# Attention on eight cores: scores and output products issued back to back, transposes and output products one slot later

**Trace summary.** One profiled execution on the slowest core, in us unless ns is written; L12 is line 12 of the kernel. 1 busy time (PEld: TensorE's weight loads), 2 busy tenths in 40 slices (PEclk: granted clock), 3 DMA queues, 4 the chain that ended last, 5 costly groups with the idle time before them and its releaser, 6 DMA issues.

```text
span 444.5 us, 13598 instructions; the slowest of 8 cores (440.3 to 444.5 us)
## 1 busy us (share of the span) xinstructions
PE 426.8 (96%) x4846; PEld 361.5 (81%) x4846; DVE 359.3 (81%) x819; ACT 296.5 (67%) x1251; POOL 302.8 (68%) x581
## 2 busy tenths in 40 slices
PE   8879999999999999999999999999999999999965
PEld 8767888888888888888888888888888888777754
DVE  1999888888898888888888888888788888766652
ACT  4214767767776776777677767766766776677771
POOL 4924877777777787777767777777777686666650
PEclk9999999999999999999999999999999999999996
DMA  6436567657666657567656766666665554555551
GB/s 166 119 87 133 129 157 168 179 131 195 160 166 175 170 153 185 141 159 184 175 124 183 182 173 145 165 169 169 157 174 156 160 133 120 138 146 147 149 150 73
DMA packets 106997, 68.28 MB, mean 154 GB/s; under 512 B 73905, under 2 KB 90546, under 8 KB 106930
## 3 DMA queue, kind: packets, MB, share of 16 engines
q1 hardware_dynamic: 106930, 67.41, 59.5%
HBM read 17.04 MB, written 16.78 MB: 76 GB/s over the span
## 4 chain that ended last, share of the span: by engine, by line
PE 83%; DVE 8%; POOL 3%; ACT 2%; DMA 1%; SPq 1%; issue 1%; POOLq 0%; DVEq 0%
PE o_bank L508 15%; PE s_banks L483 13%; PE t_bank L495 12%; PE vru_banks L469 10%; PE qk_bank L458 6%; PE qk_bank L459 6%; PE qk_bank L460 6%; PE vru_banks L471 6%; PE vru_banks L470 6%; POOL attn L247 3%; DVE vr L347 3%; PE t_bank L446 2%; ACT attn L289 2%; DVE xsum L339 1%; DVE qk L331 1%; DMA out<-o_sb 1%
## 5 line engine op out<-in xcount | busy, mean ns | idle before, releaser
L247 POOL TENSOR_SCALAR attn<-attn,row_inv,unary 128x128 f32<-128x128 f32 x504 | 219.9, 451 | 116.6 <-DVE row_inv L366 116.0
L289 ACT ACTIVATE attn<-s_banks,neg_max 128x128 f32<-128x128 f32 x472 | 169.0, 383 | 55.6 <-DVE neg_max L360 55.6
L283 ACT COPY attn_t<-t_bank 128x512 f32<-128x512 f32 x128 | 75.8, 592 | 60.9 <-PE t_bank L495 60.1
L289 ACT ACTIVATION_READ_ACCUMULATOR attn<-s_banks,neg_max 128x1 f32 x472 | 104.0, 220 | 0.0
L347 DVE TENSOR_TENSOR vr<-vru_banks,bvru 128x512 f32<-128x512 f32 x120 | 82.2, 685 | 13.4 <-PE vru_banks L471 13.4
L236 POOL TENSOR_TENSOR x_lo<-x_in,x_hi 128x512 fp32r<-128x512 f32 x64 | 81.8, 1283 | 13.7 <-ACT x_hi L279 13.7
L331 DVE TENSOR_TENSOR qk<-qk_bank,offset 128x512 f32<-128x512 f32 x128 | 87.6, 684 | 1.7 <-PE qk_bank L460 1.5
L360 DVE TENSOR_REDUCE neg_max<-s_banks 128x4 f32<-128x512 f32 x118 | 75.9, 684 | 14.7 <-PE s_banks L483 14.7
L495 PE MATMUL t_bank<-ident,attn 128*128 128x128 f32 x512 | 78.8, 277 | 7.8 <-POOL attn L247 3.7
L469 PE MATMUL vru_banks<-wvru_hi,x_lo 128*128 128x258 f32 x240 | 79.9, 333 | 4.8 <-DVE u_logit L353 4.7
L495 PEld LDWEIGHTS t_bank<-ident,attn 128*128 128x128 f32 x512 | 62.3, 142 | 26.5 <-POOL attn L247 8.7
(11 more groups left out here) (58 smaller groups left out, 420.1 us busy)
## 6 DMA issues: line engine op xcount, KB each, us to landing
x_in<-x SPq DMA_DIRECT2D x64, 256.0 KB, 3.3
qk<-qk SPq DMA_DIRECT2D x128, 128.0 KB, 3.2
v<-vr SPq DMA_DIRECT2D x256, 64.0 KB, 2.4
out<-o_sb SPq DMA_DIRECT2D x64, 256.0 KB, 3.3
wvru<-w_vru SPq DMA_DIRECT2D x1, 129.0 KB, 2.5
wqk<-w_qk SPq DMA_DIRECT2D x1, 128.0 KB, 5.4
b_row<-b_vru SPq DMA_DIRECT2D x1, 1.0 KB
bqk<-b_qk SPq DMA_DIRECT2D x1, 2.0 KB, 5.5
```

The costliest lines, as they stand in the source:

```text
L247: last = nc.gpsimd.tensor_scalar(attn[:, c % ATTN_RING, g, b, :], attn[:, c % ATTN_RING, g, b, :], row_inv[:, c % 2, g, b:b + 1], unary[:, ...
L289: last = nc.scalar.activation(attn[:, c % ATTN_RING, g, b, :], score_banks(c)[:, g * BANK + b * N:g * BANK + (b + 1) * N], ACT.Exp, bias=n ...
```

**Old kernel.**

| what | value |
|---|---|
| time, median of 3 runs | 447.47 us (447.19 to 448.95) |
| profiled execution: its time, its span on the slowest core | 446.27 us, 444.5 us |
| spans of the 8 cores | 440.3 to 444.5 us |
| PE busy | 426.8 us (96%) |
| weight loads (PEld) busy | 361.5 us (81%) |
| DVE, POOL, ACT busy | 359.3 (81%), 302.8 (68%), 296.5 us (67%) |
| chain that ended last | PE 83%, DVE 8%, POOL 3%, ACT 2% |
| mean granted TensorE clock, per core | 0.992 to 1.000 |

**Task.**

```python
unary = softmax(x @ unary_w.T + unary_b, axis=tokens)            # one weight per head and token
query, key, value = (x @ w.T + b for q, k, v)                    # reshaped to (bs*2, 128, 64)
pair = softmax(centred(query) @ centred(key).T / 8)              # centred: minus the mean over tokens
output = (unary + pair) @ value + x @ res_w.T + res_b
```

**Modification.** PE issues the output products right after the scores, ahead of the first values. The transposes take group `s - 4` instead of `s - 3`, the output products group `s - 5` instead of `s - 4`, and the loop ends one slot later. ACT does both halves of the exponentials before the first copy of transposed weights. DVE does the output addition right after the maxima, and centres KEY after the second reciprocal. The rings of `row_sum`, `row_inv` and of the output tiles grow from 2 to 4, and the token values cross by DMA one slot later.

```diff
@@ -63,7 +63,7 @@
         def sem(name):
             return ctx.enter_context(nc.semaphore(name))
 
-        X_RING, SPLIT_RING, VR_RING, QK_RING, V_RING, ATTN_RING, OUT_RING = 6, SPAN + 3, SPAN + 6, 3, 4, 4, 2
+        X_RING, SPLIT_RING, VR_RING, QK_RING, V_RING, ATTN_RING, ROW_RING, OUT_RING = 6, SPAN + 3, SPAN + 6, 3, 4, 4, 4, 4
 
 
         ident = sb("ident", [128, 128])
@@ -91,8 +91,8 @@
 
         qk = sb("qk", [128, QK_RING, 2, GROUP, NH + 1, FH])
         neg_max = sb("neg_max", [N, 2, NH, GROUP])
-        row_sum = sb("row_sum", [N, 2, NH, GROUP])
-        row_inv = sb("row_inv", [N, 2, NH, GROUP])
+        row_sum = sb("row_sum", [N, ROW_RING, NH, GROUP])
+        row_inv = sb("row_inv", [N, ROW_RING, NH, GROUP])
         attn = sb("attn", [N, ATTN_RING, NH, GROUP, N])
         attn_t = sb("attn_t", [N, 2, GROUP, NH, N])
         o_sb = sb("o_sb", [F, OUT_RING, GROUP, A])
@@ -145,7 +145,7 @@
         WARM = 22
         SHARED = 2
         FIRST = -SPAN - 1
-        LAST = GROUPS + 4
+        LAST = GROUPS + 5
 
         def span(t):
             return t // SPAN + 1
@@ -201,7 +201,7 @@
                 load(t)
 
             for s in range(FIRST, LAST + 1):
-                e, ahead = s - 5, s + SPAN + X_RING
+                e, ahead = s - 6, s + SPAN + X_RING
                 if exists(e):
 
                     sp.wait_ge(o_copied, e + 1)
@@ -213,8 +213,8 @@
                                  qk[half(1), s % QK_RING, :, :, 0, :]).then_inc(qk_crossed[s % QK_RING], DMA)
                     sp.dma_start(qk[half(1), s % QK_RING, :, :, 1, :],
                                  qk[half(0), s % QK_RING, :, :, 2, :]).then_inc(qk_crossed[s % QK_RING], DMA)
-                if exists(s - 1):
-                    token_values(s - 1)
+                if exists(s - 2):
+                    token_values(s - 2)
                 if ahead >= X_RING and exists(ahead):
 
                     sp.wait_ge(lo_ready, ahead - X_RING + 1)
@@ -246,7 +246,7 @@
                         at = c % SPAN * GROUP + b
                         last = nc.gpsimd.tensor_scalar(
                             attn[:, c % ATTN_RING, g, b, :], attn[:, c % ATTN_RING, g, b, :],
-                            row_inv[:, c % 2, g, b:b + 1], unary[:, c // SPAN % 2, g, at:at + 1], ALU.mult, ALU.add)
+                            row_inv[:, c % ROW_RING, g, b:b + 1], unary[:, c // SPAN % 2, g, at:at + 1], ALU.mult, ALU.add)
                     last.then_inc(attn_ready, 1)
 
             def constants():
@@ -288,11 +288,11 @@
                 for b in range(GROUP):
                     last = nc.scalar.activation(
                         attn[:, c % ATTN_RING, g, b, :], score_banks(c)[:, g * BANK + b * N:g * BANK + (b + 1) * N], ACT.Exp,
-                        bias=neg_max[:, c % 2, g, b:b + 1], scale=1.0, accum_out=row_sum[:, c % 2, g, b:b + 1])
+                        bias=neg_max[:, c % 2, g, b:b + 1], scale=1.0, accum_out=row_sum[:, c % ROW_RING, g, b:b + 1])
                 last.then_inc(exp_done, 1)
 
             for s in range(FIRST, LAST):
-                a, c, t = s + SPAN + 1, s - 2, s - 3
+                a, c, t = s + SPAN + 1, s - 2, s - 4
                 if exists(t - 1):
                     attn_t_copy(t - 1, 1)
                 if exists(a):
@@ -304,10 +304,9 @@
                     nc.scalar.copy(wqk_hi[:, :, :], wqk[:, :, :]).then_inc(wqk_hi_ready, 1)
                 if exists(c):
                     exponentials(c, 0)
+                    exponentials(c, 1)
                 if exists(t):
                     attn_t_copy(t, 0)
-                if exists(c):
-                    exponentials(c, 1)
                 if s % SPAN == 0 and exists(s):
                     act.wait_ge(u_max_ready, span(s))
                     for h in range(NH):
@@ -363,7 +362,7 @@
 
             def inverse(c, g):
                 dve.wait_ge(exp_done, 2 * c + g + 1)
-                nc.vector.reciprocal(row_inv[:, c % 2, g, :], row_sum[:, c % 2, g, :]).then_inc(inv_ready, 1)
+                nc.vector.reciprocal(row_inv[:, c % ROW_RING, g, :], row_sum[:, c % ROW_RING, g, :]).then_inc(inv_ready, 1)
 
             def weights(c, g):
                 dve.wait_ge(inv_ready, 2 * c + g + 1)
@@ -386,7 +385,7 @@
                     ALU.add).then_inc(o_copied, 1)
 
             for s in range(FIRST, LAST):
-                u, c, d = s + SPAN, s - 2, s - 4
+                u, c, d = s + SPAN, s - 2, s - 5
                 j = s % SPAN
                 if exists(u):
                     sums(u)
@@ -401,6 +400,8 @@
                     ).then_inc(u_soft_ready, 1)
                 if exists(c):
                     maxima(c)
+                if exists(d):
+                    output(d)
                 if exists(u):
                     values(u, 0)
                 if j == 0 and exists(s):
@@ -413,16 +414,14 @@
                     centre(s, QUERY)
                 if exists(c):
                     inverse(c, 0)
-                if exists(d):
-                    output(d)
                 if exists(u):
                     values(u, 1)
-                if exists(s):
-                    centre(s, KEY)
                 if exists(c):
                     inverse(c, 1)
                     if shared(c):
                         weights(c, 1)
+                if exists(s):
+                    centre(s, KEY)
                 if j == 1 and exists(s - 1):
                     dve.wait_ge(unary_turned, span(s))
                     nc.vector.tensor_copy(unary[:, s // SPAN % 2, :, :],
@@ -512,10 +511,12 @@
                 last.then_inc(o_ready, 1)
 
             for s in range(FIRST, LAST):
-                u, c, t, d = s + SPAN, s - 2, s - 3, s - 4
+                u, c, t, d = s + SPAN, s - 2, s - 4, s - 5
                 j = s % SPAN
                 if exists(c):
                     scores(c)
+                if exists(d):
+                    weighted(d)
                 if exists(u):
                     values(u, 0)
                 if j == 0 and exists(s):
@@ -530,8 +531,6 @@
                     project(s, QUERY)
                 if exists(t):
                     turn_attn(t, 0)
-                if exists(d):
-                    weighted(d)
                 if exists(u):
                     values(u, 1)
                 if exists(s):
```

**Predicted.** The prediction took TensorE to bound the steady stretch, with slots of 6.29 us. From 447.5 us it took 8 (joined blocks), 3 (late slots) and 1 (drain), giving 435.5 us, range 429 to 443.

**Outcome.** The kernel needs nearly the same time, 0.47% more.

The changed kernel takes 449.40 us (median of 17 runs, 447.33 to 451.73) against 447.47 us before: ratio 1.0047, 95% interval 1.0025 to 1.0069. Slower by about half a per cent, where 435.5 us was predicted. The profiled execution is the longest of the 17, 451.73 us; its slowest core spans 449.8 us. The mean span of its cores, 445.4 us, is close to that of all 17 (445.2 us).

What follows compares the result with a forecast made beforehand.

Steps and rivals of the forecast that it cites:

- The other engines have room: ACT's first copy of transposed weights, after eight exponentials, was estimated to end about 0.2 us before TensorE needs the bank.
- The route to the other side: That copy, or VectorE's key centring, comes late: TensorE waits some 0.3 us in 60 slots, about 453 us; slower: chance 0.06.
- Near the end, one more slot of distance removes the wait for POOL, 3 us: In slots without values, transposes wait 3.3 us for POOL's weights; one more slot of distance should save 3 us.
- The drain gains 1 us, and the extra slot holds only work that was there before: In the drain, output products (1.98 us) move ahead of the last transposes into a softmax wait: 1 us net.
- Joining the partial-array blocks saves 8 us: In 54 slots with blocks and values, one entry and exit instead of two: 11 us, or 6; 8 taken.

**Why the prediction was wrong.**

The main cause of the outcome: in the slots without values the first copy of transposed weights waits behind all eight exponentials, TensorE waits for the copy, and that gives back what the joined blocks win. The nine steps from slot 56 on took 54.3 us instead of 47.7. With the copy put between the exponentials in those slots alone, they took 49.3 us and the kernel 443.11 us instead of 449.40, 0.9914 of the kernel before where the full change is at 1.0047. The second loss is the drain, 3.2 us, and there the extra slot of distance weighs most.

- *The other engines have room: the copy ends 0.2 us before TensorE needs the bank.* This is the step that failed. It is true in a slot with values, 0.27 us. But the cover is made of values. In a slot without them the second transposes come right after the KEY projection, and the copy is late: scores, maxima, eight exponentials, copy and transposes close a round of 6.01 us, where such a slot took some 5.3 us before. The margin was worked out for one kind of slot and carried over to the other. The route to the other side named this very copy, at 0.3 us in each of 60 slots; it came at about 0.7 us in nine.
- *Near the end, one more slot of distance removes the wait for POOL, 3 us.* The wait did go, 3.3 us, and the nine steps still grew by 6.6 us, because TensorE then waited for ACT's copy: 10.3 us from 350 us on, where it had waited 1.0 us for it. Nor is it shown that the distance removed the wait: with the distances put back TensorE did not wait for POOL either, and the nine steps still took 54.4 us.
- *The drain gains 1 us, and the extra slot holds only work that was there before.* The drain lost 3.2 us. The output products of the last group but one did leave their place between the last transposes. But the output products of group 60 and the transposes of group 61 moved into the drain, where each piece waits for the one before and nothing runs beside it: the extra slot was put at nothing and is not free. With the distances as before, the drain was 15.9 us instead of 18.8, and the kernel took 447.39 us. The copy's place is the smaller part: moved alone it gave 0.5 us. On the slowest core most of the last items also ran at the 1.2 GHz level: the granted clock was 0.66 in its last stretch, against 0.77 to 0.91 on the others.
- *Joining the partial-array blocks saves 8 us: 11 if the passage from row halves to column halves is free, 6 if it costs as much as an entry.* Right in kind, a little too high. The usual slot with values fell from 6.29 to 6.11 us and the stretch with values by 6.8 us. Entering costs 0.12 us and was saved whole. Leaving was counted at 0.11 us and was hardly saved: the second values now stand behind f32 transposes, and their first step is 0.20 us instead of 0.12. The sum had nothing for that. The passage itself was free: scores took 1.09 us and output products 1.08 us in either order. So the 8 lies near the 6.8 partly by luck, lowered for a cost that did not come. With the output products put apart again, and distances, ACT's order and rings as changed, steady steps were back at 6.26 to 6.30 us and the kernel took 456.85 us.

Added up on the means of the cores: 6.8 won; 6.6 and 3.2 lost; 0.2 won ahead of the first scores. That is 2.8 us slower against 1.9 us in the medians of the time. Each sum comes from one profiled execution, and these lay 1.2 us below the median (kernel before) and 2.3 us above it (changed).

Not settled: 1.6 us of the nine steps, left when the copy is moved, while TensorE waits 3.5 us for DVE to centre QUERY; and the least time that the old distances allow. Undoing the distance and the copy's place together gave 442.73 us, no better within the interval than the copy's place alone. The output products then waited 3.4 us near the end for the crossing of `v`, which had been left one slot later than in the kernel before. How much of the drain's loss is the clock stays open too; on cores at full clock the distance costs 2.3 us of it.

The Trainium skill, TensorEngine Tiling (Array Packing), section Key Properties, says that changing the tiling mode drains TensorE. The 0.12 us on entering agree with it; of the 0.10 us on leaving only some 0.02 us can be that, as the rest also shows where the array stays whole. The passage from 64*128 scores to 128*64 output products is a change of mode by the list in the page's section Available Configurations too, and there the traces show no cost.

**What to carry to other kernels.**

Blocks of matmuls that split the array cost an entry, 0.12 us here, and are worth putting next to each other; what then stands behind whole-array work of another type pays part of the exit again. A reordering made for the steady slot must be costed again for every other kind of slot, above all those where the filler work has run out: follow each single-buffered bank around its round there. Where one order suits the full slots and another the thin ones, switch the order at the slot where the kind changes. A slot of distance bought for the steady stretch is paid in single file at the drain.

**What the runs showed of the hardware.**

- Passing from row halves to column halves of the array at once cost nothing that the trace shows (scores 1.09 us and output products 1.08 us in either order), while whole-array transposes ahead of either block took 0.12 us longer than ahead of values.
- An fp32r matmul that follows f32 work pays at its first step even with the array whole: 0.20 us after transposes against 0.12 us after its own kind. After a partial block it is 0.22 us, so most of that edge is not the block's.
- Cores with the same work and nearly the same waits in the drain were granted different clocks: 0.66 on one whose longest wait was 2.62 us, 0.89 on another whose longest was 2.6 us. Their drains took 22.2 and 17.7 us.
